# Two halves of a copied-weight attention stage: the second stream two steps behind the first, rounds without a stop

## What was changed

The two streams get one generator each that runs through all four rounds (`rounds`, which pads every round to 26 steps, with nothing in the added steps). Stream 1 starts two empty steps after stream 0 and stays two behind. The same is done for TensorE, ScalarE, VectorE and GpSimd; on GpSimd the gathers of the later groups run along from the beginning, as they did in the first round. SyncE's order of DMA issues is not changed, nor is any instruction, buffer or wait. The functions that place the steps existed before:

```diff
-ROUND_STEPS = {"d1": 36, "d2": 8}
+ROUND_STEPS = {"d1": 36, "d2": 8, "d3": 26}
-LAG = 0
+LAG, LAG3 = 0, 2
@@ TensorE, and in the same way ScalarE and VectorE
-            for g in range(GROUPS):
-                take_turns(*(program_d3(g, s, HALF[s]) for s in range(HALVES)))
+            take_turns(*(behind(rounds(program_d3, "d3", s), LAG3 * s) for s in range(HALVES)))
@@ GpSimd
-            for g in range(GROUPS):
-                streams = [program_d(own, "d3", g, s, HALF[s]) for s in range(HALVES)]
-                take_turns(*streams, *([gather("m2", [1, 2, 3], SLOT_TILES2, 2)] if g == 0 else []))
+            take_turns(*(behind(rounds("d3", s), LAG3 * s) for s in range(HALVES)), gather("m2", [1, 2, 3], SLOT_TILES2, 2))
```

More of the change, by code:

```diff
@@ L1510, in _ @@
             wait_load(act, "sorted_blank")
-            for g in range(GROUPS):
-                take_turns(*(program_d3(own, g, s, HALF[s]) for s in range(HALVES)))
+            take_turns(*(behind(rounds(program_d3, "d3", s), LAG3 * s) for s in range(HALVES)))
             own = Own(act, sig("act_done", 0))
```

## The computation

```python
# x: 32 sequences of 64 tokens, 128 features
# _L3_attn_ref: 16 heads of 64, rotary position, causal softmax
proj = x @ W_in.T + b_in                        # q, k, v: 3 x 1024 columns
q, k = _rope(q, sin, cos), _rope(k, sin, cos)   # halves of each head exchanged, times sin and cos, added
att = softmax(where(mask, einsum('bhqd,bhkd->bhqk', q, k) * scale, -inf))
y = einsum('bhqk,bhkd->bqhd', att, v) ; return y @ W_out.T + b_out
# _L3_xattn_ref: 16 heads of 8 against ctx_1024
attention = softmax(einsum('nqhd,nkhd->nhqk', q, k) / sqrt(8))
out = einsum('nhql,nlhd->nqhd', attention, v) ; return out @ W_o.T + b_o
x = x + _L3_attn_ref(_layernorm(x), ...)
x = x + _L3_xattn_ref(ctx_1024, ctx_1024, _layernorm(x), ...)
```

## Where the time went without the edit

| | |
|---|---|
| median of 3 runs | 1557.19 us (1553.96 to 1559.49) |
| profiled execution, its own time | 1563.3 us |
| profiled execution, span of the trace | 1561.5 us |
| TensorE matmul busy | 1065.9 us, 68% |
| VectorE busy | 898.3 us, 58% |
| ScalarE busy | 615.4 us, 39% |
| GpSimd busy | 345.7 us, 22% |
| granted TensorE clock, mean | 0.77 of full speed |

### One profiled run, no edit

One profiled execution on the slowest core, in us unless ns is written; L12 is line 12 of the kernel. 1 busy time (PEld: TensorE's weight loads), 2 busy tenths in 40 slices (PEclk: granted clock), 3 DMA queues, 4 the chain that ended last, 5 costly groups with the idle time before them and its releaser, 6 DMA issues.

```text
span 1561.5 us, 26321 instructions
## 1 busy us (share of the span) xinstructions
PE 1065.9 (68%) x10047; PEld 873.2 (56%) x10047; DVE 898.3 (58%) x2272; ACT 615.4 (39%) x1323; POOL 345.7 (22%) x447
## 2 busy tenths in 40 slices
PE   4635633894888949577576387478778689687652
PEld 2624512863667726477465377366566577575551
DVE  6595777576756666423685211177677576776711
ACT  1533633371634607132221155254545445355120
POOL 2021012041422414201415400432011010111223
PEclk7556565896969959689666599678988789788576
DMA  8000100000000000165100388241120220222053
GB/s 280 14 14 1 27 7 8 2 15 1 1 1 12 19 1 2 57 221 194 32 7 28 114 268 255 80 117 25 40 70 8 55 55 8 55 56 109 11 145 88
DMA packets 84714, 97.63 MB, mean 63 GB/s; under 512 B 19752, under 2 KB 71664, under 8 KB 84336
## 3 DMA queue, kind: packets, MB, share of 16 engines
q1 hardware_dynamic: 80496, 87.56, 19.1%
q0 software_dynamic: 4096, 8.40, 1.8%
HBM read 63.82 MB, written 15.34 MB: 51 GB/s over the span
## 4 chain that ended last, share of the span: by engine, by line
PE 45%; DVE 29%; ACT 7%; DMA 7%; POOL 5%; issue 5%; SPq 1%; DVEq 0%; POOLq 0%; ACTq 0%
PE psum L562 37%; PE psum L566 9%; DMA region_a<-e_dram 4%; DVE region_b L2141 2%; DVE region_b L2139 2%; DVE stats L1541 2%; POOL sorted_dram L2524 1%; ACT L1178 1%; DVE t_ab L2139 1%; DVE region_b L1541 1%; DVE soft L1929 1%; DVE halves_turned L2139 1%; POOL sorted_dram L2582 1%; DVE mx L1932 1%; ACT mT L1188 1%
## 5 line engine op out<-in xcount | busy, mean ns | idle before, releaser
L2466 POOL TENSOR_TENSOR soft<-soft,mx 128x512 f32<-128x512 f32 x64 | 66.7, 1042 | 291.8 <-DVE mx L1932 291.8
L1178 ACT ACTIVATE soft<-soft 128x512 f32<-128x512 f32 (+1 forms) x110 | 67.0, 616 | 132.9 <-POOL soft L2466 111.6
L566 PE MATMUL psum<-consts,xn 128*128 128x128 f32 x88 | 25.8, 403 | 130.8 <-DVE xn L1551 130.7
L562 PE MATMUL psum<-region_b,region_a 128*128 128x128 f32 (+1 forms) x696 | 93.6, 294 | 19.1 <-DMA region_a<-e_dram 18.0
L2418 POOL TENSOR_TENSOR veps<-mv,eps 128x2 f32<-128x2 f32 (+1 forms) x60 | 12.5, 208 | 424.6 <-DVE mv L1545 424.4
L562 PE MATMUL psum<-xnT,wd 128*128 128x256 f32 x312 | 102.3, 483 | 0.0
L1182 ACT ACTIVATE probsT<-psum 128x512 f32<-128x512 f32 (+1 forms) x134 | 71.2, 561 | 73.2 <-PE psum L566 72.6
L562 PEld LDWEIGHTS psum<-region_b,region_a 128*128 128x128 f32 (+1 forms) x696 | 84.6, 204 | 27.2 <-DMA region_a<-e_dram 22.9
L562 PE MATMUL psum<-region_b 64*64 64x64 f32 (+4 forms) x1312 | 64.4, 272 | 50.0 <-DVE region_b L2141 49.5
L566 PEld LDWEIGHTS psum<-consts,xn 128*128 128x128 f32 x88 | 15.0, 171 | 141.0 <-issue 132.1
L566 PE MATMUL psum<-consts,soft 128*128 128x128 f32 (+1 forms) x432 | 71.6, 296 | 31.4 <-DVE soft L1746 14.7
(11 more groups left out here) (442 smaller groups left out, 2812.2 us busy)
## 6 DMA issues: line engine op xcount, KB each, us to landing
region_a<-e_dram SPq DMA_DIRECT2D x39, 514.0 KB, 4.7
region_a<-e_dram SPq DMA_DIRECT2D x19, 768.0 KB, 5.2
halves_turned<-region_b SPq DMA_DIRECT2D x64, 128.0 KB, 2.3
t_ab<-region_b SPq DMA_DIRECT2D x64, 128.0 KB, 2.3
region_b<-e_dram SPq DMA_DIRECT2D x1, 4096.0 KB, 13.2
y_sorted_dram<-region_b SPq DMA_DIRECT2D x58, 64.0 KB, 4.5
wd<-wd_dram SPq DMA_DIRECT2D x1, 3430.0 KB, 21.7
region_b<-sorted_dram SPq DMA_DIRECT2D x13, 256.0 KB, 3.2
```

Source lines behind the costliest of these rows:

```text
L562: return nc.tensor.matmul(o, l, r, start=start, stop=stop)
L566: return nc.tensor.transpose(o, i, ident[0:n, 0:n])
L1178: own.did(nc.scalar.activation(o, i, f, **k), sig_)
L2466: own.did(G.tensor_tensor(p, p, bc(m.unsqueeze(3), [P, 2, 4, SEQ]), ALU.subtract), stage(d, "shift", s))
```

## Expected

TensorE was taken to bound the stage, 87.9 of 110 us busy a round. Savings of 22 and 9 us less 4 gave -27, a quarter coming back left -20: 1537 us, 1515 to 1556 in 8 of 10 cases.

## On the chip

Change in run time: +1.3%.

The changed kernel takes 1576.14 us (median of 4 runs, 1570.95 to 1579.38) against 1555.58 us (4 runs, 1551.2 to 1559.49): ratio 1.013, 95% interval 1.009 to 1.017, so 14 to 26 us slower. The profiled execution took 1570.95 us, its span is 1569.1 us.

A forecast was written before the change was run, and what follows sets the result against it.

The forecast's parts named there:

- the rotary waits: TensorE's scores waiting for VectorE's rotary products: 12.6 us a round down to 7, saving 22 us over four rounds.
- The wait of stream 1's first scores: Second rotary wait of a round: from 4.0 us to some 1.5, filled with the other stream's projections and outputs.
- stream 0's first scores, whose wait was to stay: First rotary wait of a round, 4.6 us: stays, since projection, copy and product are one stream's own chain.
- the two kinds of wait that the prediction named: TensorE's scores waiting for rotary products, 12.6 us a round; transposes waiting for normalized rows, 12.8 us in a two-boundary stretch.
- a quarter of the sum for new waits: Share of the -27 us expected back as new waits in the in-order queues, leaving -20 us.
- the clock: Granted clock of 0.83: may rise a little with shorter pauses; nothing added for it.
- The boundary term: TensorE's wait between rounds: 5.1 us down to 2, saving 3 at each of three boundaries, 9 us.
- The two lone steps at the end: Stage end: stream 1's last two steps run alone and cost about 4 us.
- The way to slower: VectorE's sum of stream 0's probabilities delays stream 1's rotary products: two stalls of some 2 us a round, near 1573 us.

## Afterwards

### Why the prediction was wrong

**The main cause.** The change is slower because of the order in which it lets TensorE and ScalarE write two steps of a round. Stream 1's k projection is written behind stream 0's scores, which wait for VectorE's rotary products, and its move out of PSUM behind stream 0's exponentials. So stream 1's k copy follows its q copy after 12.7 and 11.0 us in the second round, 2.6 before. With only these two steps exchanged on TensorE and ScalarE, lag and open rounds kept, the kernel took 1553.5 us instead of 1576.1, and the stage 434.5 instead of 452.9. With TensorE's order alone exchanged it took 1564.7 us, with only the second of the two places exchanged on both engines 1564.65: in the stage these give 9.0 and 10.5 of the 18.4 us that the full exchange gives, about half each. Against the kernel before, timed beside each, the medians are 20.6 us more for the changed kernel, 4.6 less with both places exchanged, and 5.7 and 5.6 more with the half measures. The gain of the full exchange lies in the first, second and last round (8.2, 6.0 and 4.7 us); the third took 111.6 us against 111.1, with its k copies early too, and why is open.

TensorE's time in the stage, in us, by what it was spent on ("stop" is the changed kernel with the stop between rounds put back; the first wait for normalized rows starts ahead of the stage and is left out of that row):

| | before | changed | two steps exchanged | stop |
|---|---|---|---|---|
| waits of stream 0's first scores | 16.4 | 27.2 | 22.0 | 28.1 |
| waits of stream 1's first scores | 17.6 | 5.9 | 6.8 | 2.9 |
| waits of both streams' scores, second eight heads | 15.6 | 29.8 | 9.9 | 31.4 |
| waits for normalized rows | 25.7 | 16.9 | 17.1 | 24.8 |
| all other idle time | 12.4 | 14.0 | 25.0 | 14.5 |
| busy, 3,696 matmuls | 350.7 | 359.1 | 353.7 | 351.0 |
| stage | 438.3 | 452.9 | 434.5 | 452.7 |

**The step that failed: the rotary waits, 12.6 us down to 7 a round, 22 us in all, because TensorE has the other stream's projections and outputs to do meanwhile.** They rose from 49.5 to 62.9 us over the stage instead. The forecast counted stream 1's k projection as work that fills the wait, without looking where it stands in the order. It stands behind the scores that wait, and an engine that takes its instructions in order cannot draw it forward. The Trainium skill says it in "PSUM — Partial Sum Buffer", section "Engine vs sequencer instructions": ScalarE's queue is a strict FIFO, and matmuls start and complete in program order. The trace agrees: the k projection began at 1133.63 us, when the scores that had waited until 1130.38 were through. The wait of stream 1's first scores did shrink as forecast, by 11.7 us over the stage. But stream 0's first scores, whose wait was to stay, wait 10.8 us more: before, the projections of both streams ran ahead of them. And the second eight heads, which the prediction had not looked at by themselves (its 7 us leave them about 0.9 a round, 4.0 before, with no reason given), wait 14.2 us more. Even with the two steps exchanged the waits for rotary products were 38.7 us, 10.8 less than before and not 22.

**Waits added up as time.** With the two steps exchanged the two kinds of wait that the prediction named were 19.4 us shorter than before (10.8 and 8.6), yet the stage was only 3.8 us shorter, and the kernel's gain, 1553.5 against 1558.1 us, is not clear of the noise. Other idle time took back 12.6 us and slower matmuls 3.0. The prediction allowed a quarter of the sum for new waits and put the clock at nothing, or a small gain; in the changed kernel TensorE's busy time rose by 8.4 us with the same matmuls, more than half of the 14.6 us. How much of that belongs to the change is open, since the same code ahead of the stage was busy 9 us less in that execution than in the one before.

**The boundary term, 3 us at each of three boundaries.** The wait itself was forecast well: 5.1 us before, 1.2 to 2.0 after. But the open rounds brought the stage no time. With the lag kept and the stop put back, the waits for normalized rows were 7.9 us longer over the stage, and the stage took 452.75 against 452.9 us. From stream 0's last write of `x` in a round to its first rotary copy in the next it took 11.9 to 12.1 us before, 12.7 to 12.8 with the stop and 10.7 to 11.0 in the changed kernel: the boundary itself did get shorter, by 1.0 to 1.4 us against before. Against the stop, TensorE's busy time was 8.1 us longer in the changed kernel, which is as much as the waits had given. Whether the open rounds made the matmuls slower, or these two executions differ in it anyway, is not settled.

**The two lone steps at the end, 4 us.** Near: stream 1's last write of `x` came 3.7 us after stream 0's, 0.8 us before the change, so 2.9 us longer.

**The way to slower** named the wrong in-order queue, VectorE's sum of probabilities ahead of the rotary products. VectorE did wait for the exponentials, 7.3 us over the stage against 1.6 before; but with that order kept and only TensorE's and ScalarE's exchanged, it waited 8.7 us and the loss was gone. That the 1573 us of this way came near the measured time is luck: the mechanism was another.

**The first round's 5.9 us** is 4 more than the middle ones. TensorE's busy time in it rose from 88.2 to 92.5 us, which makes most of the 5.9. In the chain of waits of the changed kernel its two rotary copies landed after 4.20 us each, while GpSimd's gathers ran, and after 2.34 and 2.31 us in the second round:

```profile
1005.03 4.20 DMA halves_turned<-region_b
...
1120.66 2.34 DMA halves_turned<-region_b
```

Before, one copy of the first round lay on the chain (3.11 us). That the gathers slow the round is not shown: no run took them away, with the two steps exchanged and the gathers kept the round took 107.6 us, less than before, and in the third round of that run, with no gather, a copy landed after 3.84 us.

**Open:** the medians differ by 20.6 us, the stage of the two profiled executions by 14.6, and these two executions as a whole by only 7.7, because the changed kernel's began the stage 8.0 us earlier. The change does not touch the code ahead of the stage; in the eight profiled executions the stage began anywhere between 989.8 and 1002.8 us. So the stage times say more of the change than single whole executions do, and the difference between 14.6 and 20.6 is not placed.

### What to carry to other kernels

When two streams share in-order engines, a lag is not one change: it decides, engine by engine, which step of one stream stands behind a wait of the other. Before choosing a lag, write out the merged order at each step that waits, and put work that starts a long chain (a projection with a copy behind it) ahead of the instruction that waits. A removed wait is not yet time: here 19.4 us of waits went with the better order and the stage got 3.8 us shorter. What other waits and the clock give back has to be priced too.

### What the runs showed of the hardware

TensorE ran at half clock right behind two of the longer waits of the changed kernel's second round, and the matmuls there pay for it. The scores of stream 0's second eight heads, and the stretch of these scores and the output projection behind them, with the granted clock in the last column but two:

```profile
1158.46 3.32 PE L562 MATMUL psum<-region_b 64*64 64x64 f32 x64 [4.14 <-DVE region_b L2139]
...
1158.50:1165.20 6.70, 6.70 (x80) 6.58 (x81) 3.92 (x7) 1.74 (x3) 2.08 (x2) 0.50 0.36 81
```

After the idle 4.14 us the granted clock was 0.50, the lower level of 1.2 GHz, and the 64 score matmuls took 3.32 us. It was 0.50 too behind the wait of 5.93 us, from 1130.4 to 1133.7 us. With the two steps exchanged TensorE had not waited before the same scores; the stretch around them ran at 1.00, the 2.4 GHz level, and they took 1.91 us:

```profile
1154.50:1160.00 5.50, 5.48 (x111) 5.26 (x112) 3.44 (x7) 1.87 (x5) 0.82 (x1) 1.00 0.65 153
```

So behind a wait of some 4 us the scores took 1.4 us more, and the 16 matmuls of the output projection that follow 1.7 us more (3.78 against 2.05). Over the stage the 1,024 score matmuls took 46.3 us in the changed kernel, 40.0 before and 41.5 with the two steps exchanged.
